# Scaling and adding a finished product: one VectorE pass, or ScalarE and GpSimd one after the other

### What does this kernel compute?

```python
def rms_norm(x):
    return x * jax.lax.rsqrt(jnp.mean(x * x, axis=-1, keepdims=True) + EPS)

def act_quant(x):
    scale = 127.0 / jnp.clip(jnp.max(jnp.abs(x), axis=-1, keepdims=True), 1e-05)
    q = jnp.clip(jnp.round(x * scale), -128.0, 127.0) / scale
    return x + jax.lax.stop_gradient(q - x)

def bitlinear158(x, w, b):
    xq = act_quant(rms_norm(x))
    wq = weight_quant(w)
    return jnp.einsum('bsd,od->bso', xq, wq) + b

h = jax.nn.silu(bitlinear158(x, w1, b1))       # inner width 1024
h = jax.nn.gelu(h, approximate=False)
h = layer_norm(h, ln_g, ln_b)
return bitlinear158(h, w2, b2)                  # back to 256, and x = x + this
```

### What does the change do?

ScalarE gets an operation of its own (`act_y`): it reads the product from its bank, multiplies it by the column and writes it to one of two slots of the SBUF buffer `xn`. GpSimd (`pool_y`) adds that slot to the row. The VectorE pass that did both is taken out. TensorE's wait for a free bank, and GpSimd's for a free column, now look at ScalarE's new semaphore instead of `x_new`; ScalarE's loop becomes one step longer, VectorE's three steps shorter, GpSimd's two steps longer.

```diff
+            def act_y(act, t, u):
+
+                act.wait_ge(s["y_ps"], t + 1)
+                act.wait_ge(s["unscale"], NB + t + 1)
+                wait(act, s["x_new"], t - 1)
+                act.activation(slot2(xn, u, D), Y[u][:, 0:D], ACT.Identity, scale=unscale[u]
+                               ).then_inc(s["y_scaled"], 1)
...
                     act_int(act, t - 2, u)
+                if there(t - 3):
+                    act_y(act, t - 3, 1 - u)
                 if there(t):
                     act.wait_ge(s["ln"], t + 1)
...
                     pe.wait_ge(s["qT"], NB + t - 1)
-                    wait(pe, s["x_new"], t - 3)
+                    wait(pe, s["y_scaled"], t - 3)
...
-                if there(t - 4):
-                    dve.wait_ge(s["y_ps"], t - 3)
-                    dve.wait_ge(s["x_bias"], t - 3)
-                    dve.wait_ge(s["unscale"], NB + t - 3)
-                    dve.scalar_tensor_tensor(tile_of(x, t - 4), Y[u][:, 0:D], unscale[u],
-                                             tile_of(x, t - 4), ALU.mult, ALU.add
-                                             ).then_inc(s["x_new"], 1)
...
+            def pool_y(pool, t, u):
+                pool.wait_ge(s["y_scaled"], t + 1)
+                pool.wait_ge(s["x_bias"], t + 1)
+                pool.tensor_tensor(tile_of(x, t), tile_of(x, t), slot2(xn, u, D), ALU.add
+                                   ).then_inc(s["x_new"], 1)
+
             def pool_second(pool, t, u, i):
+                if there(t - 4):
+                    pool_y(pool, t - 4, u)
                 if there(t + 1):
                     pool_rstd(pool, t + 1, 1 - u)
                 if there(t + 2):
                     pool_mean(pool, t + 2, u)
                 if there(t - 2):
-                    pool_unscale(pool, t - 2, u, 1, (s["x_new"], t - 3))
+                    pool_unscale(pool, t - 2, u, 1, (s["y_scaled"], t - 3))
...
-                for t in range(NB + 2):
+                for t in range(NB + 3):
                     act_second(act, t, t % 2)
...
-                pipeline(dve, lambda t, u, i: dve_second(dve, t, u, i), 0, 4)
+                pipeline(dve, lambda t, u, i: dve_second(dve, t, u, i), 0, 1)
...
-                pipeline(pool, lambda t, u, i: pool_second(pool, t, u, i), 2, 2)
+                pipeline(pool, lambda t, u, i: pool_second(pool, t, u, i), 2, 4)
```

More of the change, by code:

```diff
@@ L1621, in feed_forward @@
                 "var", "eps2", "rstd", "centred", "ln", "y_ps", "x_bias", "x_new", "h_bias", "unscale",
-                "moments")}
+                "moments", "y_scaled")}
             w32 = [xn_all[:, 0:2048], xn_all[:, 2048:4096]]
```

### What does the profiler show before the change?

How to read it: one execution, slowest core, us unless ns; L and a number is a source line. 1 busy time by engine, 2 the same in 40 slices (tenths; PEclk the granted TensorE clock), 3 DMA queues, 4 the chain that set the end, 5 groups by cost and what they waited for, 6 DMA issues and landing times.

```text
span 676.5 us, 15765 instructions
## 1 busy us (share of the span) xinstructions
PE 598.0 (88%) x4624; PEld 459.1 (68%) x4626; DVE 521.5 (77%) x1189; ACT 394.4 (58%) x826; POOL 324.6 (48%) x632
## 2 busy tenths in 40 slices
PE   6999999998999799999998689999998777649786
PEld 5788888875655565588886578888887533237565
DVE  5788999984999977353226689999999578699995
ACT  2677777773333133263331467777777367878993
POOL 1243555534998441233313634433333568486882
PEclk9999999999999999999999789999999699968999
DMA  8401000010346861523334200000000000000011
GB/s 288 156 3 35 2 0 0 0 33 12 62 67 195 326 237 35 172 71 90 83 71 139 63 26 9 2 2 0 0 0 1 1 1 1 0 0 2 0 63 63
DMA packets 23779, 39.13 MB, mean 58 GB/s; under 512 B 2864, under 2 KB 20032, under 8 KB 22576
## 3 DMA queue, kind: packets, MB, share of 16 engines
q1 hardware_dynamic: 21760, 33.31, 15.4%
q0 software_dynamic: 1968, 5.16, 3.0%
HBM read 31.22 MB, written 7.24 MB: 57 GB/s over the span
## 4 chain that ended last, share of the span: by engine, by line
PE 58%; DVE 16%; issue 14%; POOL 5%; ACT 2%; DMA 2%; DVEq 2%; SPq 0%; POOLq 0%; ACTq 0%
PE ps L801 6%; PE ps L334 6%; PE ps L1288 6%; PE ps L362 4%; PE ps L372 4%; PE ps L321 4%; PE ps L1156 4%; PE ps L382 3%; PE ps L344 3%; PE ps L1298 3%; DVE work L576 3%; DVE work L582 2%; DVE wide L1970 2%; PE ps L1215 2%; PE ps L399 2%
## 5 line engine op out<-in xcount | busy, mean ns | idle before, releaser
L497 ACT COPY wide<-ps 128x512 f32<-128x512 f32 x126 | 74.5, 593 | 43.2 <-PE ps L334 41.1
L229 POOL TENSOR_TENSOR var_eps<-mv,powers 128x1 f32<-128x1 f32 x80 | 16.7, 208 | 157.0 <-DVE mv L220 156.9
L576 DVE TENSOR_REDUCE work<-ps 128x8 f32<-128x1024 f32 x64 | 77.9, 1218 | 12.4 <-PE ps L321 12.3
L492 ACT ACTIVATE work<-work 128x1024 f32<-128x1024 f32 x64 | 68.4, 1069 | 20.2 <-DVE work L582 19.9
L334 PE MATMUL ps<-ident,work 128*128 128x128 f32 x512 | 75.8, 280 | 3.2 <-DVE work L605 1.2
L582 DVE TENSOR_TENSOR work<-ps,work 128x1024 f32<-128x1024 f32 x64 | 77.9, 1217 | 0.6
L334 PEld LDWEIGHTS ps<-ident,work 128*128 128x128 f32 x512 | 58.7, 143 | 19.2 <-issue 13.2
L1923 PE MATMUL ps<-w_o,wide 128*128 128x128 f32 x256 | 35.6, 297 | 25.6 <-DVE w_o L1962 12.7
L1334 POOL DMA_INDIRECT work<-tokens,small x23 | 23.4, 1018 | 63.3 <-PE ps L1263 45.9
L1923 PEld LDWEIGHTS ps<-w_o,wide 128*128 128x128 f32 x256 | 33.2, 210 | 29.3 <-DVE wide L1952 15.5
L362 PE MATMUL ps<-xnT,w_qkv 128*128 128x128 f32 x256 | 38.4, 296 | 12.5 <-DVE work L582 9.8
(11 more groups left out here) (233 smaller groups left out, 1531.9 us busy)
## 6 DMA issues: line engine op xcount, KB each, us to landing
wide<-in_expert_gu SPq DMA_DIRECT2D x1, 4096.0 KB, 14.1
sorted_y<-work SPq DMA_DIRECT2D x23, 128.0 KB, 1.7
xn_all<-in_ctx_rev_t SPq DMA_DIRECT2D x1, 2048.0 KB, 10.4
small<-hank SPq DMA_DIRECT2D x16, 128.0 KB, 3.8
w_qkv<-hank SPq DMA_DIRECT2D x16, 128.0 KB, 3.8
wide<-in_expert_d SPq DMA_DIRECT2D x1, 2048.0 KB, 9.2
ctx_sb<-in_ctx SPq DMA_DIRECT2D x1, 2048.0 KB, 8.4
ctxT<-in_ctx_t SPq DMA_DIRECT2D x1, 2048.0 KB, 13.0
```

Source lines behind the costliest of these rows:

```text
L492: act.activation(prob2[g], prob2[g], ACT.Exp, scale=ATT_SCALE).then_inc(s["exp"], 1)
L497: act.copy(probT[r], turned(t, r)).then_inc(s["pT"], 1)
L576: dve.tensor_reduce(mxs[:, 8 * g:8 * g + 8], S2[g], AX.X, ALU.max).then_inc(s["mx"], 1)
```

### What were the times without the change?

| quantity | before |
|---|---|
| median time | 677.09 us (676.9 to 684.29, 3 runs) |
| profiled execution, its own time | 678.24 us |
| span of the profiled execution | 676.5 us |
| mean granted TensorE clock | 0.965 |
| busy over the span | PE 598.0 (88%), DVE 521.5 (77%), ACT 394.4 (58%), POOL 324.6 (48%) |
| busy in 600 to 660 us (60 us) | PE 49.02, DVE 58.90, ACT 54.59, POOL 45.54 |
| busy in 660 to 676.5 us (16.5 us) | PE 11.42, DVE 8.73, ACT 5.33, POOL 4.07 |

### Did it help?

Slower: a run takes 0.59% more time than it did.

The changed kernel takes 683.36 us (median of 19 runs) where the kernel before takes 678.3 us in as many: by the ratio 1.0059 (95% interval 1.0039 to 1.0079), so 4.0 us slower (0.0059 x 678.3), between 2.6 and 5.4 us. The ratio counts fast runs alone; three executions of the changed kernel, at 691.8 to 693.4 us, fell in a slower state of the chip and are left out. The prediction was 1.4 us above 677.09 us.

The account below looks back on a forecast made before the run. The prediction took ScalarE, at about 4.78 us a tile, to become the bound in place of VectorE. It summed 677.1 + 0.4 + 0.8 = 678.3 us, plus 0.2 us for GpSimd: 678.5 us, range 676.0 to 681.5 us.

Parts of the forecast that it names:

- the last diagonal: Behind variance pass 15, the last square passes and diagonals were to come about 0.4 us later.
- ScalarE becomes the bound: Second half of the last feed-forward stage: ScalarE needs about 4.40 + 0.38 = 4.78 us a tile, against VectorE's 4.23.
- the middle gives nothing back: Tiles up to 15: variance pass 15 ends near 661.7 us, just where VectorE needed it before, so no time is gained.
- VectorE's relief: Per tile, removing the 0.48 us pass saves VectorE 0.39 us, leaving about 4.23 us if alone.
- the case for a faster kernel: ScalarE issues the new pass in about 0.2 us; part of VectorE's 0.39 us shows in the last tiles: about 676.0 us.
- GpSimd's share: Each tile's 0.73 us addition should fit GpSimd's idle time but may delay the next tile's factors: 0.2 us added.
- The hand-overs at the end: Last tile: scaling about 0.44 us, a hand-over and a 727 ns addition replace a 0.48 us pass: about 0.8 us more.

### Why was the prediction wrong?

The forecast was 1.4 us slower; it came out 4.0 us slower by the timed runs and 4.2 us by the stretches of the stage: 1.76 us in the run of tiles, 0.54 us at the last diagonal, 0.79 us in the hand-overs of the last tile and 1.11 us between the last addition and the end of the program. Forecast were 0, 0.4, 0.8 and 0 for these four, and 0.2 for GpSimd. The largest part, the 1.76 us, comes from ScalarE's pace: from tile 4 to tile 15 the tiles now follow each other every 4.78 us instead of every 4.62 us.

**That ScalarE becomes the bound was right.** Its pitch was forecast at 4.78 us and is 4.76 us. It is also the main cause of the loss in the run of tiles: with ScalarE's pass cut to one column and GpSimd's addition in full, the stretch over the tiles fell from 70.81 to 68.47 us, below the 69.05 us of the kernel before; with ScalarE's extra pass alone, and everything else as before, it was 70.86 us, of which up to 1.06 us come from two tiles at the start in which ScalarE waited at the low TensorE clock. These are stretches of one profiled execution each; the timed runs are too noisy to separate the kernel with the short ScalarE pass (1.0053 of the kernel before, 1.0004 to 1.0102) from the changed one (1.0059).

**The step that failed: "the middle gives nothing back", because the variance pass of tile 15 ends near 661.7 us, just where VectorE needs it.** The forecast was that the slack there would take up ScalarE's delay, so that the run of tiles costs nothing. The variance pass did start where it was forecast (660.44 us against 660.5), but by luck: the profiled execution had begun the stage 0.9 us later (593.54 us against 592.64), and counted from there the pass came 2.9 us later than before, not 3.9, mainly because two waits of 0.6 us that ScalarE had in the kernel before, at the low TensorE clock, were not there. And VectorE does not meet ScalarE there. It meets it one operation earlier, at the squares pass (L1922), by way of GpSimd: squares, then GpSimd's L1723 and its power operation L1728, then VectorE's L1742, the diagonal, the largest magnitude, and only then the next first layer-norm pass. The timeline of the changed kernel shows the chain of one tile:

```profile
650.08 0.19 ACT L1922 ACTIVATION_READ_ACCUMULATOR work<-wide 128x1 f32 x1
650.35 0.19 POOL L1723 TENSOR_TENSOR ffn_cols<-ffn_cols,powers 128x1 f32<-128x1 f32 x1 [1.08 <-ACT work L1922]
...
650.45 1.28 DVE L1962 SCALAR_TENSOR_TENSOR wide<-wide,ffn_cols,xn_all 128x1024 f32 x1
...
650.62 1.52 POOL L1728 TENSOR_TENSOR ffn_cols<-ffn_cols,powers 128x1 f32<-128x1 f32 x1
...
652.26 0.21 DVE L1742 TENSOR_SCALAR ffn_cols<-ffn_cols 128x1 f32<-128x1 f32 x1 [0.53 <-POOL ffn_cols L1728]
...
654.11 1.27 DVE L1980 SCALAR_TENSOR_TENSOR wide<-wide,ffn_cols,xn_all 128x1024 f32 x1
```

The squares end at 650.27 us, and the next first layer-norm pass starts 3.84 us later. Of these 1.85 us are fixed work from L1742 on, and GpSimd's operations ahead of it, unhindered, are about 1 us more. So the slack was not the 4 us between the variance pass and its reader. VectorE's own pitch, 4.53 to 4.60 us, is shorter than ScalarE's 4.76, so tile by tile its second layer-norm pass moves ahead against the squares, until it starts just before GpSimd's power operation, as at 650.45 and 650.62. The power operation then takes 1.52 us instead of 0.55 (where it starts only 0.02 us behind the pass, as at 641.34 us, it still takes 0.55) and ends 0.41 us behind that pass, VectorE waits 0.53 us, and it is thrown back to ScalarE's pace: from tile 4 to tile 15 its first passes are (664.35 - 611.75) / 11 = 4.78 us apart. Behind the second passes of tiles 9, 12 and 13 it waited for the power operation for 0.44, 0.53 and 0.85 us, 1.82 us in all, which is about the 1.76 us that the tiles lost; behind that of tile 15 it waited 0.44 us once more. In tile 13 the whole chain of GpSimd had slipped: two of its small operations beside VectorE's passes took 1.05 and 1.16 us, and it held ScalarE for 0.71 us too. In the kernel before, the same power operation ran well ahead of the second pass, and nothing waited (L1970 and L1952 are the two passes there):

```profile
652.21 0.55 POOL L1728 TENSOR_TENSOR ffn_cols<-ffn_cols,powers 128x1 f32<-128x1 f32 x1
652.45 1.27 DVE L1970 SCALAR_TENSOR_TENSOR wide<-wide,ffn_cols,xn_all 128x1024 f32 x1
...
654.03 1.27 DVE L1952 SCALAR_TENSOR_TENSOR wide<-wide,ffn_cols,xn_all 128x1024 f32 x1
...
655.23 0.21 DVE L1742 TENSOR_SCALAR ffn_cols<-ffn_cols 128x1 f32<-128x1 f32 x1
```

The Trainium skill, in "SBUF — State Buffer", section "Who interferes with whom", says that a VectorE instruction with two SBUF inputs contends with a GpSimd instruction that reads SBUF, that the ports they share are an exclusive lock, and that the order of issue decides who blocks. The trace agrees: the power operation, started 0.17 us behind a pass of 1.28 us, ends only behind it.

**VectorE's relief was taken too large.** The removed pass was priced at 0.39 us a tile, the distance to the next operation; the time of the forecast did not use it, but the case for a faster kernel did. That next operation reads what the one before it wrote. With the pass gone and nothing else changed, the two layer-norm passes start 1.38 us apart instead of 1.58, and the pitch is 4.43 us, not 4.23: 0.20 us a tile. With GpSimd's addition beside it the diagonal pass takes 474 ns in the mean instead of 346, which eats over half of that. With the addition cut to one column, or given to VectorE, it is 0.35 us again. By the same section of the Trainium skill a `tensor_scalar` of VectorE can run in a mode that takes the ports it shares with GpSimd, and whichever is issued first blocks the other; the diagonal beside the addition agrees with that (addition at 657.94 us for 0.72 us, diagonal at 658.08 us for 0.66 us).

**GpSimd's share was sized too small.** Its addition takes 0.73 us as forecast, and beside a ScalarE pass of one column it left the stretch over the tiles at 68.47 us, below the kernel before, but 1.4 us above the 67.08 us of the kernel in which VectorE's pass is left out and nothing put in its place: the longer diagonal (444 ns in the mean) takes back most of VectorE's relief. Beside ScalarE's full pass it cost time against the kernel before as well: with ScalarE scaling and VectorE adding, the stretch over the tiles took 70.03 us, 0.98 above before and 0.78 below the changed kernel. So of the 1.76 us about 1.0 comes with ScalarE's pass and about 0.8 more with the addition on GpSimd, where 0.2 was forecast. The kernel with GpSimd's addition cut to one column took 72.15 us there, but lost 2.1 us of it to a TensorE clock that stayed low longer; without them it would be 70.05, which agrees. That last step is argued, not run.

**The hand-overs at the end were right:** 0.8 us forecast, 0.79 measured, 0.47 us of scaling, 0.08 us of hand-over and 0.72 us of addition in the place of 0.48 us.

**Missing from the sum: the end of the program.** With VectorE making the last addition, the span ends 2.51 to 2.61 us after it; with GpSimd making it, 3.72 to 3.78 us after it, though the store starts and lasts the same. The kernel before, with one tiny GpSimd operation added behind its last row that nobody waits for, ended 3.97 instead of 2.61 us after VectorE's last pass, so 1.36 us later. This is 1.1 us of the 4.2.

### What carries over to other kernels?

Slack is counted on every path between two engines, through the small operations of a third one as well, and the shortest counts; a buffered result with 4 us to spare says nothing about a smaller one computed beside it. An operation that stands between a writer and its reader on the same engine is worth less than its pitch, as its going uncovers the wait for the write. Moving work to ScalarE and GpSimd pays only if both have room in the same stage (ScalarE had 0.2 us a tile, for 0.36 us of work), and the last operation of a kernel is better not on GpSimd.

### What did the runs show of the hardware?

- The program's end lies 3.70 to 3.78 us behind GpSimd's last operation (four kernels, with last operations of 0.19 and 0.72 us), though the same store, behind a last operation of VectorE, lets it end after 2.51 to 2.61 us (three kernels). What the chip does in that time stays open.
- A VectorE pass of 128x1024 that waits for the pass before it starts 1.38 us after that one's start, an independent operation 1.20 us after (both passes last 1.27 to 1.28 us).
- The TensorE clock came up at different times in different executions of the same stage. TensorE is idle for 12.8 us ahead of its first matmul there, and the granted clock is then 0.50, the lower of its two levels. It was at 1.00 from about 605 us in the profile of the changed kernel, 11 us into the stage, but only from about 619 us, 22 us into the stage, in that of the kernel with GpSimd's addition cut to one column. In the kernel before a second stretch at 0.50, up to 612.6 us, cost ScalarE two waits of 0.6 us that VectorE's pitch of 4.62 us did not show. In the kernel with the short addition, where ScalarE was the bound, the 2.1 us were not caught up; 0.80 us of them were a wait of ScalarE's new pass for the product itself.
